# Turning whole strips into two pairs of banks, message and self terms as 64-column products, and the first strips of the next batch in the stage before

## The chip, the core and the metric

The kernel runs on one core of one Trainium2 chip. The metric is the device time in microseconds (us). TensorE (PE) multiplies, VectorE (DVE) and ScalarE (ACT) do the elementwise work, GpSimd (POOL) small vector work, and SyncE (SP) issues most transfers. The engines run side by side, each in its own order, and wait for each other by semaphores.

## What is computed

Eight batches, each with rows `x` (2048 x 64) and a dense matrix `adj` (2048 x 2048), all fp32. Four layers follow each other, each with a layernorm and a ReLU in front and a residual sum behind:

```python
h = max(layernorm(x), 0)
x = x + w_scale * D (0.5*(adj + adj.T) * sigmoid(U @ U.T)) D @ h     # D: 1/sqrt of the row sums
h = max(layernorm(x), 0)
x = x + ((adj + I) @ h) / rowsum(adj + I)                            # MEAN
h = max(layernorm(x), 0)
H = relu(adj @ (h @ Wm0.T) + h @ Ws0.T + b0)                         # CONV0
H = relu(adj @ (H @ Wm1.T) + H @ Ws1.T + b1)                         # CONV1
x = x + adj @ (H @ Wm2.T) + H @ Ws2.T + b2                           # CONV2
h = max(layernorm(x), 0)
x = x + (adj / max(rowsum(adj), 1)) @ h                              # MESSAGES
```

The first layer needs `adj` and its transpose; the five products behind it need the transpose alone as the moving operand.

## The kernel before

**Five products per batch.** The transposed matrix of a batch lies in SBUF as `aT`, 16 tiles of 128 x 2048 (16 MB). Each of MEAN, CONV0, CONV1, CONV2 and MESSAGES is 16 groups (L744). A group (g, m) takes two tiles of `aT` and the half g of their columns; for each tile it issues two products of 64 stationary columns, e = 0 and 1, which write the lower and upper 64 partitions of the bank `pacc[g]`. The two halves run side by side. An fp32 product is two instructions in the trace, so a group is eight, in four pairs. Behind the last group of a half comes its follow-up, at places written out in `FOLLOW`: `fold` (ACT copies the bank), `rows` (PE turns it back, four 128 x 128 transposes, L694; DVE updates `x`), `norm` (a layernorm on DVE, 15 instructions), `turn` (PE turns the normed rows, L705; ACT copies them to `hT`, L471), `msg` (four products of 128 columns with the message weights into half of `strip`, L715; DVE copies them to `stat`, L597) and `self` (one 128-column product with the self weights that opens the sum in `pacc[g]`, L722). Between the convolutions `relu` (ACT) makes `hT` directly from `pacc[g]`.

**The first layer, one batch ahead.** `adj` of the next batch k is worked through in 32 units of 128 x 1024, two to a strip of 128 rows. For each unit SP loads the rows (`nat`, six slots, L329) and the mirror block (`col`, three slots behind the first batch, L320). The step `turned`: PE turns the mirror block in eight 128 x 128 transposes into the two banks `strip` (L656); ACT sums the rows (L426) and copies the turned block out (L436), which then goes to DRAM (`turned_adj`); DVE adds both (L551). The step `sim`: PE makes the logits in two fp16 products of 64 rows, side by side, into `logits` (L672); ACT takes the sigmoid (L445); DVE multiplies and sums (L558). `degree` on POOL makes from a strip's sums the scaled rows `xs`, and `kprod` multiplies the strip into `kacc` (L685, eight instructions in four pairs). From DRAM the turned matrix is loaded into `aT` (the fills) as MESSAGES lets its tiles go. `xnorm` is the layernorm of the next batch's `x`, `coef` its coefficients.

**Order.** `schedule` writes one list of steps, and each engine walks through it in that order. The groups of a batch are slots 0 to 79, and everything else is put behind a slot: `turned` of unit u at `UNIT_AT[u]`, `sim` one later, `kprod` of a strip with a later `sim`. The first batch has no stage before it: its 32 units are the head. `transfers` writes SP's order, and SP waits at the front of its queue for a slot to be free (`strip_turned` for `col`, `k_used` for `nat`, `a_freed` for fills, `x_final` for outs).

**Banks.** Eight in all: `logits` 2, `strip` 2, `kacc` 2, `pacc` 2. `strip` serves turned units and, half by half, turn and msg; PE waits until ACT or DVE has emptied it (`bank_free`). A logits product waits in the body until DVE has multiplied the unit before (`k_ready`).

## Time and profile before

| | us |
|---|---|
| median of 3 runs | 2072.93 (2071.1 to 2073.31) |
| the profiled execution | 2075.74 |
| its span, first to last instruction | 2073.9 |
| TensorE busy in it | 1927.6 (93%) |
| VectorE, ScalarE, GpSimd busy | 1100.9, 851.6, 481.4 |
| mean granted TensorE clock | 0.972 of 2.4 GHz |

Busy is the time in which an engine has at least one instruction under way. PE counts matmuls, and PEld counts the loads of stationary operands, which overlap them; a waiting or starting PE can look busy for the 0.16 us that a product's result needs to come out. The granted clock is 1 or 0.5 at any time. All times are counted from the start of the span.

### The profile page before, as it was taken

Reading aid. Unit: us, or ns where it says so; the run is one execution under the profiler, and the core shown is the slowest. Engines: PE = TensorE matmul, PEld = TensorE weight load, DVE = VectorE, ACT = ScalarE, POOL = GpSimd, SP = SyncE. Lnnn points to the kernel's source line nnn. Section 1 sums busy time; section 2 is a strip of 40 time slices with the busy share of each in tenths; the row PEclk is TensorE's granted clock in tenths of the full one; section 3 lists DMA queues with packets and bytes.
Section 4 is the critical chain, followed back from the end, with each engine's and each line's share of the span. In section 5 each row is a group of like instructions: output and inputs, shape, how many; then the busy total and the mean of one; then the engine's idle time right before and its main releaser. Section 6 shows DMA issues by size and latency. Waiting matters only on the chain.

```text
span 2073.9 us, 26081 instructions
## 1 busy us (share of the span) xinstructions
PE 1927.6 (93%) x9544; PEld 756.9 (36%) x9544; DVE 1100.9 (53%) x1981; ACT 851.6 (41%) x1144; POOL 481.4 (23%) x1416
## 2 busy tenths in 40 slices
PE   5768999999999999999999999999999999999998
PEld 3323433334333333333333334333343334433332
DVE  6657544674456644565445654466544674455302
ACT  5852455135551355423553245523455135550000
POOL 2541233013330133202332123311233112330000
PEclk7988999999999999999999999999999999999999
DMA  7983788868889588795888958887788868877000
GB/s 204 292 251 112 242 290 260 330 218 275 274 275 368 163 289 273 253 396 165 285 271 275 362 188 280 274 309 277 235 289 257 331 220 277 264 237 321 14 1 10
DMA packets 387376, 513.74 MB, mean 248 GB/s; under 512 B 49330, under 2 KB 311474, under 8 KB 372914
## 3 DMA queue, kind: packets, MB, share of 16 engines
q1 hardware_dynamic: 352930, 394.50, 59.0%
q10 hardware_dynamic: 34320, 117.59, 14.2%
q8 instruction: 76, 1.25, 0.2%
q14 instruction: 50, 0.41, 0.1%
HBM read 390.40 MB, written 121.63 MB: 247 GB/s over the span
## 4 chain that ended last, share of the span: by engine, by line
PE 80%; DVE 10%; ACT 4%; issue 3%; DMA 2%; POOL 1%; SPq 0%; ACTq 0%; DVEq 0%; POOLq 0%
PE pacc L744 49%; PE strip L656 10%; PE kacc L685 10%; PE logits L672 3%; PE strip L715 3%; PE pacc L722 2%; ACT col L436 2%; ACT nat L426 1%; DMA nat<-in_adj 1%; PE pacc L694 1%; DVE tmp L510 1%; DVE small L511 1%; DVE small L508 1%; DMA col<-in_adj 1%; DVE stat L509 1%
## 5 line engine op out<-in xcount | busy, mean ns | idle before, releaser
L744 PE MATMUL pacc<-aT,stat 128*64 128x512 f32 x4096 | 961.4, 602 | 14.8 <-DVE stat L522 14.8
L551 DVE TENSOR_TENSOR nat<-nat,col 128x1024 f32<-128x1024 f32 x224 | 274.7, 1226 | 416.6 <-ACT col L436 416.6
L744 PEld LDWEIGHTS pacc<-aT,stat 128*64 128x64 f32 x4096 | 270.0, 137 | 519.7 <-issue 501.7
L558 DVE SCALAR_TENSOR_TENSOR nat<-nat,logits 128x1024 f32<-128x1024 f32 x240 | 293.1, 1221 | 200.3 <-ACT logits L445 199.3
L436 ACT ACTIVATE col<-strip 128x1024 f32<-128x1024 f32 x224 | 228.4, 1020 | 335.7 <-PE strip L656 335.7
L445 ACT ACTIVATE logits<-logits 128x1024 f32<-128x1024 f32 x240 | 242.1, 1009 | 267.1 <-PE logits L672 263.6
L379 POOL TENSOR_TENSOR tiny<-kdeg 128x1 f32<-128x1 f32 x128 | 29.8, 233 | 1266.8 <-DVE nat L558 1266.8
L656 PE MATMUL strip<-ident,col 128*128 128x128 f32 x2048 | 285.5, 283 | 28.3 <-ACT aT L436 22.0
L426 ACT ACTIVATE nat<-nat 128x1024 f32<-128x1024 f32 x256 | 268.7, 1050 | 68.0 <-DVE coef L533 53.1
L656 PEld LDWEIGHTS strip<-ident,col 128*128 128x128 f32 x2048 | 224.5, 143 | 171.5 <-issue 132.4
L685 PE MATMUL kacc<-nat,xs 128*64 128x512 f32 x1024 | 254.7, 619 | 11.0 <-POOL xs L395 11.0
L744 PE MATMUL pacc<-aT,hm 128*64 128x512 f32 x1024 | 251.7, 633 | 6.4 <-issue 6.4
L395 POOL TENSOR_SCALAR xs<-hk,dcol 128x64 f32<-128x64 f32 x128 | 134.9, 1054 | 13.2
L461 ACT ACTIVATE yT<-pacc 128x512 f32<-128x512 f32 x32 | 19.1, 598 | 259.9 <-PE pacc L744 259.9
L744 PEld LDWEIGHTS pacc<-aT,hm 128*64 128x64 f32 x1024 | 71.6, 144 | 140.6 <-issue 140.6
L672 PE MATMUL logits<-uT 64*128 64x512 f16 x480 | 95.3, 394 | 26.6 <-DVE nat L558 24.8
L685 PEld LDWEIGHTS kacc<-nat,xs 128*64 128x64 f32 x1024 | 64.6, 139 | 122.7 <-issue 109.3
L672 PEld LDWEIGHTS logits<-uT 64*128 64x128 f16 x480 | 23.1, 93 | 212.4 <-issue 121.1
L715 PE MATMUL strip<-wT,hT 128*128 128x128 f32 x384 | 59.2, 300 | 30.7 <-ACT col L436 29.9
L597 DVE COPY stat<-strip 128x512 f32<-128x512 f32 x48 | 33.1, 690 | 84.7 <-PE strip L715 84.7
L715 PEld LDWEIGHTS strip<-wT,hT 128*128 128x128 f32 x384 | 49.7, 202 | 57.1 <-ACT col L436 34.9
L551 DVE TENSOR_TENSOR nat<-nat,aT 128x1024 f32<-128x1024 f32 x32 | 39.3, 1227 | 36.4 <-ACT aT L436 36.3
(92 smaller groups left out, 1130.5 us busy)
## 6 DMA issues: line engine op xcount, KB each, us to landing
col<-in_adj SPq DMA_DIRECT2D x256, 512.0 KB, 5.7
nat<-in_adj SPq DMA_DIRECT2D x256, 512.0 KB, 5.8
turned_adj<-col ACTq DMA_DIRECT2D x224, 512.0 KB, 6.3
aT<-turned_adj SPq DMA_DIRECT2D x56, 2048.0 KB, 12.6
xb<-in_x SPq DMA_DIRECT2D x8, 512.0 KB, 8.6
out<-xb SPq DMA_DIRECT2D x16, 256.0 KB, 7.5
aT<-in_L_gnn_U ACTq DMA_DIRECT2D x1, 128.0 KB, 5.7
aT<-in_L_gnn_Wm SPq DMA_DIRECT2D x6, 16.0 KB
```

Source lines behind the costliest of these rows:

```text
L395: nc.gpsimd.tensor_scalar(xs[:, i % 2, :], hk[:, i, :], d, None, ALU.mult).then_inc(dh_ready, 1)
L426: nc.scalar.activation(rows, rows, ACT.Copy, accum_out=rsum[:, u // 2, u % 2:u % 2 + 1])\
L436: nc.scalar.activation(to, strip[:, :], ACT.Copy).then_inc(turned_ready, 1)
L445: nc.scalar.activation(bank[:, :], bank[:, :], ACT.Sigmoid, scale=1.0 / U_SCALE ** 2)\
L551: nc.vector.tensor_tensor(rows, rows, turned_rows, ALU.add).then_inc(sum_ready, 1)
L558: nc.vector.scalar_tensor_tensor(rows, rows, 1.0, sim_bank(k, u)[:, :], ALU.mult, ALU.mult, accum_out=kdeg[:, u // 2, u % 2:u % 2 + 1]).th ...
L656: mm = nc.tensor.transpose(strip[:, j * P:(j + 1) * P], col[:, s, j * P:(j + 1) * P], ident[:, :])
L672: mm = nc.tensor.matmul(sim_bank(k, u)[:, e * CHUNK:(e + 1) * CHUNK], uT[e * C:(e + 1) * C, 0, i * P:(i + 1) * P], uT[e * C:(e + 1) * C, 1 ...
L685: mm = nc.tensor.matmul(kacc[g][e * C:(e + 1) * C, :], xs[:, i % 2, :], tiles_of(rows, e), start=(i == 0), stop=(i == STRIPS - 1))
L715: mm = nc.tensor.matmul(bank[:, j * P:(j + 1) * P], hT[:, g, j * P:(j + 1) * P], wT[:, 2 * (p - CONV0), :], start=True, stop=True)
L722: nc.tensor.matmul(pacc[g][:, :], wT[:, 2 * (p - CONV0) + 1, :], hT[:, g, :], start=True, stop=False, skip_group_check=True)
L744: mm = nc.tensor.matmul(pacc[g][e * C:(e + 1) * C, :], rows[:, t, :], tiles_of(aT[:, t, g * PAIR:(g + 1) * PAIR], e), start=(first and t = ...
```

## The change

Both units of a strip are turned one behind the other, and their logits follow as a pair of steps two slots later. The banks `logits` and `strip` become `units[0]` and `units[1]`: unit u is turned into pair u % 2, copied out, and its logits are written into the same pair, which is free for the next strip once DVE has multiplied. In the head `pacc` is a third such pair. `turn` and `msg` use `pacc[g]` instead; `msg` and `self` are split into two products of 64 columns, and `self` waits for the copy of the messages. The row sums, the sum of both blocks and the multiplication become steps of their own (`sums`, `add`, `mult`). The first two strips of a batch move into MESSAGES and up to MEAN of the stage before (slots -8 and -1), one strip goes into MEAN's follow-up, `xnorm`, `coef` and the norms behind the K product move. For the second batch there are lists of their own. In the head the rows are loaded into tiles of `aT`, three tiles ahead of where the turned block goes, and the turning of U follows two units. The logits' products stay as they were. The diff, cut to its core (left out: the same renames on ACT and DVE, `coef3` in two copies, `coef0` replaced by `dcol`, and semaphores):

```diff
+TILES_AHEAD = NAT // 2
 UNITS, STRIPS = 32, 16
-HEAD_LAG, BODY_LAG = 3, 2
+HEAD_LAG = 4
...
 FOLLOW = {
-    MEAN: [("fold", 0, 11), ("rows", 0, 12), ("norm", 0, 12), ("fold", 1, 15), ("rows", 1, 15), ("turn", 0, 15),
-           ("spare", 0, 15), ("msg", 0, 15), ("self", 0, 15), ("norm", 1, 15), ("turn", 1, 18), ("msg", 1, 19),
-           ("self", 1, 19)],
+    MEAN: [("fold", 0, 11), ("rows", 0, 12), ("norm", 0, 12), ("fold", 1, 15), ("strip", 0, 15), ("rows", 1, 15),
+           ("turn", 0, 15), ("product", 2, 15), ("msg", 0, 15), ("logits", 0, 15), ("self", 0, 15), ("norm", 1, 15),
+           ("vector", 0, 15), ("turn", 1, 18), ("msg", 1, 19), ("product", 1, 19), ("self", 1, 19)],
     CONV0: [("relu", 0, 11), ("msg", 0, 12), ("self", 0, 15), ("relu", 1, 15), ("msg", 1, 17), ("self", 1, 18)],
...
-    MESSAGES: [("fold", 0, 13), ("rows", 0, 14), ("fold", 1, 15), ("rows", 1, 17)],
+    MESSAGES: [("fold", 0, 13), ("rows", 0, 14), ("fold", 1, 15), ("rows", 1, 16)],
 }
...
-UNIT_AT = [1, 4, 7, 9, 17, 20] + [22 + n // 2 * 3 + n % 2 for n in range(26)]
-KPROD_AT = {0: 15, 15: 67}
-SPARE = 1
-XNORM_AT = (1, 4)
-K_ROWS_AT = ((68, 69), (68, 71))
+STRIP_AT = [-8, -1, 8, 15, 21, 25, 28, 32, 36, 39, 43, 46, 50, 54, 57, 61]
+SECOND_STRIP_AT = [-1, 5, 15, 20, 23, 27, 30, 33, 37, 40, 43, 47, 50, 54, 57, 61]
+IN_FOLLOW, SECOND_IN_FOLLOW = 3, 2
+XNORM_AT, SECOND_XNORM_AT = (-13, 28), (2, 28)
+LAST_KPROD_AT = 67
+COEF_AT = 67
+K_FOLD_AT, K_ROWS_AT, K_NORM_AT = 68, 69, (69, 78)
...
+    head = [("sums", 0, 0), ("turned", 0, 0), ("sums", 0, 1), ("turned", 0, 1), ("uturn",)]
     for u in range(UNITS):
-        steps += [("turned", 0, u), ("sim", 0, u)]
...
+        if u > 1:
+            head += [("sums", 0, u), ("turned", 0, u)]
+        if u > 0:
+            head += [("add", 0, u - 1), ("sim", 0, u - 1), ("mult", 0, u - 1)]
+        if u == 2:
+            head.append(("xnorm", 0, 0))
         if u == 9:
...
+            head += [("weights",), ("xnorm", 0, 1)]
         done = u - 1 - HEAD_LAG
         if done >= 0 and done % 2 == 0:
-            steps.append(("kprod", 0, done // 2))
...
+            head.append(("kprod", 0, done // 2))
+    head += [("add", 0, UNITS - 1), ("sim", 0, UNITS - 1), ("mult", 0, UNITS - 1), ("coef", 0)]
+    head += [("kprod", 0, i) for i in range(STRIPS) if 2 * i + 1 + HEAD_LAG > UNITS - 1]
+    head += [(name, 0, K_PRODUCT, g) for name in ("fold", "rows", "norm") for g in range(2)]
...
+        follows = SECOND_IN_FOLLOW if b == 0 else IN_FOLLOW
...
+                to = behind[first + GROUPS * p + at]
+                if name in ("strip", "logits", "vector", "product"):
+                    if k < batches:
+                        to += {"strip": both("turned", k, follows), "logits": both("sim", k, follows),
+                               "vector": both("add", k, follows) + both("mult", k, follows),
+                               "product": [("kprod", k, follows - g)]}[name]
+                else:
+                    to.append((name, b, p + 1 if name in ("msg", "self") else p, g))
         if k < batches:
-            behind[first + SPAN + 1].append(("coef", k))
+            for g in range(2):
+                behind[first + (XNORM_AT if b else SECOND_XNORM_AT)[g]].append(("xnorm", k, g))
+            for i, at in enumerate(STRIP_AT if b else SECOND_STRIP_AT):
+                behind[first + at - 1] += both("sums", k, i)
+                if i != follows:
+                    behind[first + at] += both("turned", k, i)
+                    behind[first + at + 2] += both("add", k, i) + both("sim", k, i) + both("mult", k, i)
+                if i and i - 1 not in (follows - 2, follows - 1):
+                    behind[first + at + 3].append(("kprod", k, i - 1))
+            behind[first + LAST_KPROD_AT].append(("kprod", k, STRIPS - 1))
+            behind[first + COEF_AT].append(("coef", k))
+            for g in range(2):
+                behind[first + K_FOLD_AT].append(("fold", k, K_PRODUCT, g))
+                behind[first + K_ROWS_AT].append(("rows", k, K_PRODUCT, g))
+            for g in range(2):
+                behind[first + K_NORM_AT[g]].append(("norm", k, K_PRODUCT, g))
+    steps = head + [s for n in range(-GROUPS, 0) for s in behind[n]]
...
-    order = [("x", 0)]
+    order = []
     for u in range(UNITS):
         order += [("col", 0, u), ("nat", 0, u)]
+        if u == 1:
+            order.append(("x", 0))
...
-    if batches > 1:
-        order += before_fills(1) + [("col", 1, 3)] + behind_fills(1)
-    for k in range(1, batches):
-        for u in range(5, UNITS):
-            order.append(("col", k, u))
-            if u > 5:
-                order.append(("nat", k, u))
-        fills = [("fill", k, m) for m in range(8)]
-        outs = [("out", k - 1, g) for g in range(2)]
-        if k + 1 < batches:
-            order += before_fills(k + 1) + fills[:7] + [("col", k + 1, 3)] + fills[7:] + behind_fills(k + 1) + outs
-        else:
+    for k in range(1, batches + 1):
+        fills = [("fill", k - 1, m) for m in range(8)] if k > 1 else []
+        outs = [("out", k - 2, g) for g in range(2)] if k > 1 else []
+        if k == batches:
             order += fills + outs
+            break
+        order += [("x", k), ("col", k, 0), ("nat", k, 0), ("col", k, 1), ("nat", k, 1), ("col", k, 2), ("nat", k, 2),
+                  ("nat", k, 3)]
+        order += fills[:2] + [("nat", k, 4), ("nat", k, 5)] + fills[2:4] + [("col", k, 3), ("col", k, 4)] + fills[4:]
+        order += outs[:1] + [("col", k, 5), ("col", k, 6)] + outs[1:] + [("nat", k, 6), ("nat", k, 7)]
+        for u in range(7, UNITS, 2):
+            order += [(name, k, n) for name, n in (("col", u), ("col", u + 1), ("nat", u + 1), ("nat", u + 2))
+                      if n < UNITS]
...
+    def pair_of(k, u):
+        return u % (2 if k else 3)
+    in_pair, held = {}, [None, None, ("uturn",)]
     for s in steps:
-        if s[0] in ("turned", "weights"):
-            in_bank[s] = set(held)
-            held = [s, s]
...
+        if s[0] in ("turned", "sim"):
+            in_pair[s], held[pair_of(*s[1:])] = held[pair_of(*s[1:])], s
+        elif s[0] == "weights":
+            in_pair[s], held[WEIGHTS_PAIR] = held[WEIGHTS_PAIR], s
...
+        def rows_of(k, u):
+            if in_tile(k, u):
+                return aT[:, u // 2 + TILES_AHEAD, u % 2 * PAIR:(u % 2 + 1) * PAIR]
+            return nat[:, nat_slot(k, u), :]
+        def unit_pair(k, u):
+            return units[pair_of(k, u)]
...
-                    if n >= NAT:
+                    if k:
                         sp.wait_ge(k_used, (n - NAT) // 2 + 1)
-                    sp.dma_start(nat[:, nat_slot(k, u), :], adj[k, i * P:(i + 1) * P, h * PAIR:(h + 1) * PAIR])\
-                        .then_inc(nat_loaded[nat_slot(k, u)], 16)
+                    elif i + TILES_AHEAD == T - 2:
+                        sp.wait_ge(u_turned, 4)
+                        sp.wait_ge(weights_turned, 1)
+                    sp.dma_start(rows_of(k, u), adj[k, i * P:(i + 1) * P, h * PAIR:(h + 1) * PAIR])\
+                        .then_inc(tile_loaded[u] if in_tile(k, u) else nat_loaded[nat_slot(k, u)], 16)
...
-                if i == 0:
-                    pool.wait_ge(hk_ready, k * 2 + 2)
+                if i % H == 0:
+                    pool.wait_ge(hk_ready, k * 2 + i // H + 1)
...
+                elif name == "sums":
+                    _, k, u = step
+                    rows = rows_of(k, u)
+                    if u == 0 and k > 0:
+                        act.wait_ge(coef_ready, k)
+                    if in_tile(k, u):
+                        act.wait_ge(tile_loaded[u], 16)
+                    else:
+                        act.wait_ge(nat_loaded[nat_slot(k, u)], 16 * nat_count(k, u))
+                    nc.scalar.activation(rows, rows, ACT.Copy, accum_out=rsum[:, u // 2, u % 2:u % 2 + 1])\
+                        .then_inc(rows_summed, 1)
                 elif name == "turned":
                     _, k, u = step
                     n = k * UNITS + u
-                    rows = nat[:, nat_slot(k, u), :]
-                    if u == 0 and k > 0:
-                        act.wait_ge(coef_ready, k)
-                    act.wait_ge(nat_loaded[nat_slot(k, u)], 16 * nat_count(k, u))
-                    nc.scalar.activation(rows, rows, ACT.Copy, accum_out=rsum[:, u // 2, u % 2:u % 2 + 1])\
-                        .then_inc(rows_summed, 1)
                     act.wait_ge(strip_turned, n + 1)
                     if k == 0:
                         to = aT[:, u // 2, (u % 2) * PAIR:(u % 2 + 1) * PAIR]
+                        if u // 2 >= TILES_AHEAD:
+                            act.wait_ge(k_used, u // 2 - TILES_AHEAD + 1)
                     else:
...
                 elif name == "turned":
                     _, k, u = step
-                    for held in in_bank[step]:
-                        bank_free(held)
+                    unit_pair_free(in_pair[step])
                     s = col_slot(k, u)
...
-                    if k:
-                        pe.wait_ge(k_ready, n)
-                    elif u >= 2:
-                        pe.wait_ge(k_ready, n - 1)
+                    pe.wait_ge(turned_ready, n + 1)
...
-                        mm = nc.tensor.matmul(sim_bank(k, u)[:, e * CHUNK:(e + 1) * CHUNK],
+                        mm = nc.tensor.matmul(unit_pair(k, u)[:, e * CHUNK:(e + 1) * CHUNK],
...
-                    for held in in_bank[step]:
-                        bank_free(held)
-                    bank = strip[:, bank_of[step] * CHUNK:(bank_of[step] + 1) * CHUNK]
                     pe.wait_ge(norm_ready, norm_n["norm", b, p, g])
...
-                        mm = nc.tensor.transpose(bank[:, j * P:(j + 1) * P],
+                        mm = nc.tensor.transpose(pacc[g][:, j * P:(j + 1) * P],
...
                 elif name == "msg":
                     _, b, p, g = step
-                    for held in in_bank[step]:
-                        bank_free(held)
-                    bank = strip[:, bank_of[step] * CHUNK:(bank_of[step] + 1) * CHUNK]
                     pe.wait_ge(hT_ready, hT_n[made(b, p, g)])
                     for j in range(4):
-                        mm = nc.tensor.matmul(bank[:, j * P:(j + 1) * P], hT[:, g, j * P:(j + 1) * P],
-                                              wT[:, 2 * (p - CONV0), :], start=True, stop=True)
+                        for e in range(2):
+                            o = j * P + e * C
+                            mm = nc.tensor.matmul(pacc[g][e * C:(e + 1) * C, j * P:(j + 1) * P], hT[:, g, o:o + C],
+                                                  wT[:, 2 * (p - CONV0), :], start=True, stop=True)
                     mm.then_inc(msg_made, 1)
                 elif name == "self":
                     _, b, p, g = step
-                    pair_free(b, p, g)
-                    pe.wait_ge(hT_ready, hT_n[made(b, p, g)])
-                    nc.tensor.matmul(pacc[g][:, :], wT[:, 2 * (p - CONV0) + 1, :], hT[:, g, :],
-                                     start=True, stop=False, skip_group_check=True)
+                    pe.wait_ge(stat_ready, msg_n["msg", b, p, g])
+                    for e in range(2):
+                        nc.tensor.matmul(pacc[g][e * C:(e + 1) * C, :],
+                                         wT[:, 2 * (p - CONV0) + 1, e * C:(e + 1) * C], hT[:, g, :],
+                                         start=True, stop=False, skip_group_check=True)
```

## Rows read from the trace of the kernel before

**Rows 1.** The page: busy time of TensorE, and the chain that ended last.
```profile
PE 1927.6 (93%) x9544; PEld 756.9 (36%) x9544; DVE 1100.9 (53%) x1981; ACT 851.6 (41%) x1144; POOL 481.4 (23%) x1416
PE 80%; DVE 10%; ACT 4%; issue 3%; DMA 2%; POOL 1%; SPq 0%; ACTq 0%; DVEq 0%; POOLq 0%
```
**Rows 2.** Windows by stage: us, busy by engine, PE clock, DMA share, GB/s.
```profile
0.00:157.05 157.05, 96.63 (x496) 50.41 (x497) 100.43 (x158) 103.88 (x138) 63.36 (x184) 0.84 0.83 247
...
1155.98:1403.57 247.59, 236.80 (x1190) 92.12 (x1188) 136.91 (x246) 105.72 (x142) 59.71 (x176) 0.99 0.81 276
...
1903.16:2073.90 170.74, 160.77 (x738) 56.99 (x734) 36.68 (x87) 8.30 (x13) 0.00 (x0) 0.97 0.12 45
```
**Rows 3.** Timeline of TensorE in one body: start, duration, line, operation.
```profile
1298.96 1.94 PE L744 MATMUL pacc<-aT,stat 128*64 128x512 f32 x8
1300.83 0.39 PE L672 MATMUL logits<-uT 64*128 64x512 f16 x2
1301.15 1.09 PE L656 MATMUL strip<-ident,col 128*128 128x128 f32 x8
1304.29 1.16 PE L715 MATMUL strip<-wT,hT 128*128 128x128 f32 x8 [2.04 <-ACT col L436]
...
1309.33 1.89 PE L744 MATMUL pacc<-aT,stat 128*64 128x512 f32 x8
1311.15 1.09 PE L656 MATMUL strip<-ident,col 128*128 128x128 f32 x8
1312.17 1.94 PE L744 MATMUL pacc<-aT,stat 128*64 128x512 f32 x8
...
1315.29 1.02 PE L722 MATMUL pacc<-hT,wT 128*128 128x512 f32 x2
```
**Rows 4.** Waits of TensorE in the body 1155.98:1403.57: total, times, longest.
```profile
PE strip L715 <- ACT col L436: 4.3, 3, 2.0
PE logits L672 <- DVE nat L558: 3.5, 1, 3.5
PE pacc L744 <- DVE stat L522: 1.9, 1, 1.9
PE strip L705 <- DVE stat L522: 1.1, 1, 1.1
```
**Rows 5.** Timeline of TensorE in that body, behind a long wait and undisturbed.
```profile
1173.19 0.39 PE L672 MATMUL logits<-uT 64*128 64x512 f16 x2 [3.48 <-DVE nat L558]
1173.51 5.35 PE L744 MATMUL pacc<-aT,hm 128*64 128x512 f32 x16
...
1364.07 5.37 PE L744 MATMUL pacc<-aT,stat 128*64 128x512 f32 x24
```
**Rows 6.** The page's groups: busy, mean ns of one, idle before.
```profile
L744 PEld LDWEIGHTS pacc<-aT,stat 128*64 128x64 f32 x4096 | 270.0, 137 | 519.7 <-issue 501.7
L558 DVE SCALAR_TENSOR_TENSOR nat<-nat,logits 128x1024 f32<-128x1024 f32 x240 | 293.1, 1221 | 200.3 <-ACT logits L445 199.3
L436 ACT ACTIVATE col<-strip 128x1024 f32<-128x1024 f32 x224 | 228.4, 1020 | 335.7 <-PE strip L656 335.7
...
L426 ACT ACTIVATE nat<-nat 128x1024 f32<-128x1024 f32 x256 | 268.7, 1050 | 68.0 <-DVE coef L533 53.1
```
**Rows 7.** Windows of the head, columns as in rows 2.
```profile
27.00:43.00 16.00, 9.07 (x34) 4.13 (x33) 9.91 (x14) 7.61 (x12) 8.57 (x22) 0.56 0.10 29
...
100.00:135.00 35.00, 25.02 (x131) 12.28 (x132) 23.16 (x30) 28.40 (x40) 18.66 (x56) 0.90 0.93 290
```
**Rows 8.** Waits of ScalarE in the head.
```profile
ACT nat L426 <- DMA nat<-in_adj: 14.4, 16, 1.7
```
**Rows 9.** Timeline of the head's end.
```profile
151.35 0.69 DVE L508 TENSOR_REDUCE small<-xb 128x8 f32<-128x512 f32 x1
...
156.26 0.69 DVE L522 SCALAR_TENSOR_TENSOR hm<-hm,small 128x512 f32<-128x512 f32 x1
...
157.06 5.32 PE L744 MATMUL pacc<-aT,hm 128*64 128x512 f32 x16 [6.41 <-issue]
```

178 lines of the change are left out of this document (69 added, 109 removed).

## Prediction

> **What bounds the kernel now.** I read the page first: TensorE is busy for 93% of the span, and the chain that ended last lies on it for 80% [rows 1]. So the time is TensorE's instruction stream, and the question is how much of that stream is not arithmetic. The stretches by stage come next [rows 2]: a head of 157.05 us (batch 0 is turned and multiplied, nothing else to do on TensorE, clock 0.84), seven bodies of 247.6 to 251.4 us (mean (1903.16 - 157.05)/7 = 249.4), and a last batch of 170.7 us with nothing of a next batch behind it.
>
> Then TensorE's timeline in one body [rows 3, 5], at full clock. From the runs of x24 and x8 a pair of 64-column products takes (5.37 - 1.94)/8 = 0.429 us, so a group of four pairs takes 1.72. Eight transposes last 1.09 us, of which some 0.16 is latency and 0.11 each is the pace. A logits pair streams 0.21 us. The starts show what is lost when the shape changes. L744 at 1309.33 to L656 at 1311.15 is 1.82 where four pairs are 1.72: 0.10 lost. From L656 to the next L744 it is 1.02 where eight transposes are 0.87: 0.15 lost. The first pair after it is 0.05 late (1.87 for 1.72 + 0.10). **A detour out of the 64-column shape into the 128-column one costs 0.30 us besides its work**; for logits alone it is 0.10 + 0.11 + 0.05 = 0.26, for logits with transposes straight behind 0.41.
>
> I counted such detours in the body that starts at 1155.98: 62, of which 19 are logits alone, 13 logits with a 128-column run behind, 30 others. That is 19 x 0.26 + 13 x 0.41 + 30 x 0.30 = 19.3 us. The work itself: 384 pairs x 0.429 = 164.7; 296 transposes x 0.109 = 32.3; 48 message products x 0.11 = 5.3; 12 self products x 0.43 (two last 1.02, of which 0.59 is one [rows 3]) = 5.2; 32 logits pairs x 0.215 = 6.9; together 214.4. 247.6 - 214.4 - 19.3 leaves 13.9 us. The waits of that body name 10.8 of them [rows 4]: messages wait for a turned strip to leave the shared banks (4.3), logits for VectorE (3.5), the MESSAGES groups and the turn for a layernorm (1.9, 1.1). Behind the long one 16 products take 5.35 us where four pairs more than x8 would make it 3.65, so 1.7 go to the lower clock [rows 5]. In the mean body this rest is 15.7 us.
>
> **The change, part by part.** (a) *Strips turned whole.* With pairs of banks by unit, both units of a strip are turned in one run of 16 transposes and both logits follow two groups later in one run. A body then has 15 runs of a strip alone, one that the strip in MEAN's follow-up shares with rows 1 and turn 0, and seven of rows or turn (MEAN rows 0, turn 1, CONV2 rows 0 and 1, both K rows as one, MESSAGES rows 0 and 1), 23 in all, and 16 of logits: 23 x 0.30 + 16 x 0.26 = 11.1 us against 19.3. (b) *Messages and self terms in 64 columns* make no detour, which is in the same count. So (a) and (b) give 8.2 us a body.
>
> Not shown by the trace is a 64-column message pair of 128 columns. A pair streams as one 128-column product does, 0.11 us. Its two weight loads run side by side (137 ns each [rows 6], and hidden under 0.43 us now). Hidden as the 128-column loads of transposes are, the cost is nil; unhidden it is 8 x 0.14 = 1.1 us per call, 6.6 per body, 53 in all. It can't be below nil by more than the 0.02 of the run's pace. I take nil, the nearer row being the transposes, and keep 53 for the range. The self term stays two pairs, 0.86 us for 0.86.
>
> For instruction overhead, a logits run of x2 lasts 0.39 us, which is one such product's own duration, so the second of a pair starts within 0.01 us of the first [rows 3]. The Trainium skill (TensorE: Matmul & The Clock Gate, "Wait — 56ns, not 53.3ns?") states that without hardware decode the sequencer needs about 62 ns per MATMUL. By that rule a message pair would take 124 ns, the 48 calls 6 us more, and the time would be 1918; the trace speaks against it here.
>
> (c) *New waits.* Messages no longer ask for strip banks, so their 4.3 us go. The self term now waits for the copy of its messages (0.69 us and two hand-offs). At slot 17 a group of 1.72 us lies between, at 12 three groups, in MEAN the logits run of 0.69: I put 0.4 us a body. Queued behind the waiting self term is all of TensorE, so without that cover it would be 0.9 each, 5 us a body. Turning a strip now waits for the product (L558) of the strip before. That one's chain after its logits is two sigmoids of 1.01, one product of 1.22 for the first bank pair, about 2.7 us, against a group and a kprod, 3.4 us, on TensorE where strips are three slots apart. It holds, with 0.7 us to spare.
>
> (d) *Layernorms moved.* The xnorm at slots 1 and 4 sat on VectorE in front of the product that freed the logits bank. At -13 and 28 it sits where the banks can wait. Counted from the end of group 25, VectorE starts the one at 28 after 9.7 us and ends it after 15.3 (5.6 us, as from 151.35 to 156.95 in the head [rows 9]), the strip's first product ends at 19.0, and its banks are wanted at 21.0. The wait of 3.5 and its 1.7 us of low clock go. (e) *First strips in MESSAGES.* Strip 0 goes to slot -8, which thins out the rest to 3.6 slots a strip. At CONV2's end 16 transposes, one more logits run and a kprod lie between rows 0 and the first MESSAGES group. By my count TensorE arrives 9.6 us after the rows, VectorE needs the rest of a product, the rows and a layernorm, 7.7: the 1.9 goes. The 1.1 at the turn stays, since a kprod there is merely exchanged for the strip. MESSAGES' rows 0 on VectorE falls behind strip 0's products, and rows 1 behind K's second norm, and both end a microsecond or two before MEAN wants their banks.
>
> So of the 14 to 16 us of waits I leave 3.5: the turn 1.1, the self terms 0.4, 2 for what hand sums miss. Bounds: 1.5 and 11. A body is then 214.4 + 11.1 + 3.5 = 229, seven 1603 instead of 1746: **143 us**.
>
> (f) *Queues.* SP gets fills between rows and columns, outs between columns; outs now can hold up rows of strip 3, needed some 14 slots later. Per body the DMA engines are busy 0.81 x 247.6 = 200 us [rows 2]; of 229 that is 0.87. The tile sums issued earlier on ScalarE cost no more than now (about 1.05 us each [rows 6]); ScalarE (105.7 us) and VectorE (136.9) are busy 46 and 60% of 229. POOL's wait per half of hk, the second coef3 and the dropped coef0 cost nothing.
>
> (g) *Head.* In 27 to 43 us the DMA engines stand nearly still (share 0.10) because six row slots wait for kprod; afterwards the head runs at 0.93 and 290 GB/s, and ScalarE has waited 14.4 us for rows [rows 7, 8]. With rows loaded into tiles of aT this hole closes: 0.9 x 16 = 14 us. ScalarE's three passes of 1.05 + 1.02 + about 1.0 are 32 x 3.0 = 96 us plus 9 at the start and 7 for uT, weights and tables, 112, so it does not take the bound before 121. The tail (layernorm of half 0 to 156.95, groups from 157.06 [rows 9]) loses the coef behind it but pays the second rows, two passes of 0.69, before that layernorm, 1.4 us, and batch 1's first strip runs ahead of MEAN, some 2 us that are in the body's count. Bounds: nothing, 20. Value: 14, to 143.
>
> (h) *Last batch.* Ten detours go (3.0), a self term now follows its copy instead of covering it (0.9): 168.2 for 170.7, bounds 1 and 5.
>
> **The sum.** 143 + 1603 + 168.2 = 1914 span, plus 1.84 of the profiled execution (2075.74 against its span 2073.9) = 1916. The median of the runs shown is 2.8 us under the profiled execution: 1913. I state 1912.
>
> **Rivals.** *Loads show*: message pairs pay their loads and self terms partly their copies, 53 us: 1965. For it: no row has such small 64-column pairs in fp32. Against: transposes hide larger loads at 0.11. *Columns come late*: only three column slots, and now two are wanted at once. The second has one strip period (9.6 us at three slots) less issue; a strip is 3.15 MB, and 68 MB took 200 us busy, so 9.2 us of DMA. One microsecond missing per strip is 7 x 16 = 112: 2025. Against: the body now turns two units per three slots just as densely and names no column wait. *Slower*: the two pairs chain strips together. The place is L656 waiting for L558 of the strip before; slack 0.7 us at three slots. Once ScalarE (sums of both units ahead of both copies) and VectorE run late by more than about 2.2 us per strip, TensorE waits 1.5 at each of 112 strips, 168 us, and behind one wait in ten loses 1.7 to the clock, 19: 2099. It decides above (2073 - 1912)/112 = 1.4 us per strip. *Waits remain*: detours fall as counted but new waits of 4 us a body appear, 28, and the head gains half, 7: 1948.
>
> **Chances.** Forecast (1885 to 1935) 0.55; waits remain 0.18; loads show 0.11; columns late 0.09; slower 0.06; 0.01 that all cancels. From these I give 1885 to 1970 as the range. Measurement tells 0.2%, some 4 us: faster 0.93, same 0.01, slower 0.06.
>
> **What would show it.** Detours per body about 39; 16 transposes in one run at 0.11; no L656 or message wait for ScalarE; L744 to L744 across messages without the 0.10; bodies of 229; DMA without the hole at 27 us and groups from 143. Message calls of 2 us, or self terms waiting over 1 us, show (b) and (c) wrong; L656 waiting for DMA or VectorE, or PEclk below 0.97 in the bodies, shows (a), (e) wrong. A body over 236 makes the prediction wrong.

## The result, and the profile after

The changed kernel takes 1978.5 us in the median of 4 runs (1976.98 to 1981.02) beside 2072.6 for the kernel before: a ratio of 0.955, 95% interval 0.953 to 0.957. The prediction said 1912, within 1885 to 1970. The profiled execution took 1976.98 us, its span 1975.2. The lines of its page that answer to [rows 1] and [rows 6], with TensorE's transposes (L679) added:

```profile
PE 1853.6 (94%) x10024; PEld 761.4 (39%) x10024; DVE 1082.4 (55%) x1981; ACT 847.6 (43%) x1144; POOL 464.4 (24%) x1416
...
PE 76%; DMA 14%; DVE 5%; issue 2%; POOL 1%; ACT 1%; DVEq 0%; POOLq 0%; ACTq 0%
...
L679 PE MATMUL unit<-ident,col 128*128 128x128 f32 x1968 | 257.4, 284 | 66.3 <-DMA col<-in_adj 58.2
```

DMA had 2% of the chain that ended last and has 14% now. TensorE stands idle for 66.3 us in front of transposes, and 58.2 of them are ended by the arrival of a column block. Windows by stage, columns as in [rows 2]: the head, the fourth body, the last batch.

```profile
0.00:141.13 141.13, 95.53 (x513) 51.33 (x513) 100.44 (x165) 105.96 (x144) 73.48 (x184) 0.86 0.98 293
859.79:1098.03 238.24, 228.79 (x1249) 93.48 (x1248) 134.42 (x246) 105.42 (x142) 55.19 (x176) 0.99 0.84 287
1805.52:1975.20 169.68, 158.02 (x798) 56.57 (x794) 40.64 (x97) 8.30 (x13) 0.00 (x0) 0.97 0.12 46
```

The head came to 141.1 us (143 predicted) and the last batch to 169.7 (168.2). The seven bodies together take 1805.52 - 141.13 = 1664.4, where 1603 was predicted. So the whole miss, 61 us, lies in the bodies: five of 238.1 to 240.0, one of 240.6 (the first, which turns 17 strips and not 16) and one of 230.0 (the last, which turns 14). TensorE's waits in the fourth body, to set against [rows 4]:

```profile
PE unit L679 <- DMA col<-in_adj: 8.2, 2, 6.0
PE pacc L722 <- DVE stat L544: 1.0, 1, 1.0
PE pacc L738 <- DVE stat L624: 0.3, 1, 0.3
```

The four waits of [rows 4] are gone but for the 1.0 at the turn, which the prediction kept. Two new ones stand there, both for a column block: 6.0 us near the body's start and 2.1 at its very end, at 1097.04. The same pair shows in TensorE's timeline around the body's start (start, duration, line, operation), where the short wait is the one that ends the third body; further on it shows how long the small products take:

```profile
839.80 1.97 PE L679 MATMUL unit<-ident,col 128*128 128x128 f32 x16
...
858.80 1.06 PE L679 MATMUL unit<-ident,col 128*128 128x128 f32 x8 [2.42 <-DMA col<-in_adj]
...
885.65 1.94 PE L679 MATMUL unit<-ident,col 128*128 128x128 f32 x8 [6.01 <-DMA col<-in_adj]
887.52 5.01 PE L761 MATMUL pacc<-aT,hm 128*64 128x512 f32 x14
...
908.62 1.04 PE L731 MATMUL pacc<-wT,hT 128*64 128x128 f32 x16
...
910.53 1.08 PE L738 MATMUL pacc<-hT,wT 128*64 128x512 f32 x4 [0.32 <-DVE stat L624]
```

The first wait is in front of the second unit of strip 1 (slot -1), the second in front of the second unit of strip 2 (slot 8). Behind the long one eight transposes last 1.94 us and not 1.09, and seven pairs of products 5.01 where 7 x 0.429 and the latency make 3.2: 2.6 us more at the lower clock (granted 0.50 from 885 to 890 us). What SP's queue did meanwhile (x2 is two transfers; the time runs to the last one's issue and holds the wait between them):

```profile
840.92 12.85 SPq L340 DMA_DIRECT2D col<-in_adj  x2
853.88 4.53 SPq L372 DMA_DIRECT2D aT<-turned_adj  x4
858.46 0.48 SPq L378 DMA_DIRECT2D out<-xb  x1
858.98 23.35 SPq L340 DMA_DIRECT2D col<-in_adj  x2
```

The two blocks that come late are column 3, issued at 840.92, and column 5, issued at 858.98 behind four fills and a store. Column 3 could not be asked for sooner: its place in SBUF is that of column 0, whose transposes start at 839.80 (the first eight of the x16). The DMA view of the second moment names column 5's way (size, median us from issue to landing):

```profile
col<-in_adj SPq DMA_DIRECT2D x1, 512.0 KB, 26.5
```

So column 5 lands at 885.5, and its transposes start at 885.65. Over the whole run the page's median for a column block is 7.6 us. Asked for column 3 alone, the view says 17.7. The windows of the stretch in which the tiles are filled, of the kernel after and then of the kernel before, whose fifth batch starts at 1155.98 (the last two columns are the DMA share and GB/s):

```profile
840.00:890.00 50.00, 41.56 (x206) 16.70 (x206) 23.71 (x47) 15.35 (x20) 5.61 (x22) 0.94 1.04 394
890.00:1050.00 160.00, 158.71 (x904) 66.11 (x902) 85.29 (x137) 82.35 (x111) 42.77 (x136) 1.00 0.77 246
```

```profile
1103.00:1130.00 27.00, 25.05 (x118) 9.02 (x116) 16.13 (x31) 8.04 (x11) 7.50 (x22) 0.94 0.70 230
1130.00:1156.00 26.00, 26.00 (x126) 8.86 (x124) 16.95 (x48) 1.68 (x3) 0.00 (x0) 1.00 0.97 395
1156.00:1180.00 24.00, 20.52 (x100) 7.86 (x98) 16.27 (x42) 7.88 (x12) 0.00 (x0) 0.93 1.03 401
1180.00:1210.00 30.00, 28.91 (x144) 10.79 (x144) 22.35 (x47) 8.69 (x12) 7.81 (x22) 1.00 0.37 108
```

This is the view that the prediction lacked. The DMA engines were already full for 50 us around the start of a batch, and busy for a third of the 30 us behind. The stage's mean of 0.81 [rows 2] hides both. Before, the full stretch held two strips, with columns 0 to 2 loaded ahead of it; only column 3 was asked for and needed inside it, and it had 22.8 us (issued at 1161.08, its transposes at 1183.88). The change puts three strips there (slots -8, -1 and 8). Column 3 now has some 15 us until TensorE is ready for it and takes 17.7, column 5 has some 21 and takes 26.5.

### The profile page after: what moved, and what is told of

It is laid out like the page before. It is cut to its first block, busy times and chain, and to the rows that moved or that the text cites. A ratio compares the mean times of both kernels' runs of the same rounds, so it can differ in the third digit from the quotient of the medians.

```text
span 1975.2 us, 26943 instructions
## 1 busy us (share of the span) xinstructions
PE 1853.6 (94%) x10024; PEld 761.4 (39%) x10024; DVE 1082.4 (55%) x1981; ACT 847.6 (43%) x1144; POOL 464.4 (24%) x1416
## 4 chain that ended last, share of the span: by engine, by line
PE 76%; DMA 14%; DVE 5%; issue 2%; POOL 1%; ACT 1%; DVEq 0%; POOLq 0%; ACTq 0%
PE pacc L761 47%; DMA col<-in_adj 13%; PE kacc L705 10%; PE unit L679 10%; PE unit L692 3%; PE pacc L738 2%; PE pacc L731 2%; PE pacc L714 1%; PE pacc L722 0%; DVE tmp L532 0%; DVE small L533 0%; PE kacc L714 0%; DMA aT<-in_L_gnn_U 0%; DVE small L530 0%; ACT unit L475 0%
## 5 line engine op out<-in xcount | busy, mean ns | idle before, releaser
L466 ACT ACTIVATE col<-unit 128x1024 f32<-128x1024 f32 x224 | 229.5, 1025 | 425.8 <-PE unit L679 377.9
L586 DVE SCALAR_TENSOR_TENSOR nat<-nat,unit 128x1024 f32<-128x1024 f32 x228 | 269.4, 1218 | 171.1 <-ACT unit L475 171.0
L475 ACT ACTIVATE unit<-unit 128x1024 f32<-128x1024 f32 x246 | 238.0, 1006 | 257.8 <-PE unit L692 257.8
L679 PE MATMUL unit<-ident,col 128*128 128x128 f32 x1968 | 257.4, 284 | 66.3 <-DMA col<-in_adj 58.2
L679 PEld LDWEIGHTS unit<-ident,col 128*128 128x128 f32 x1968 | 221.4, 145 | 171.7 <-issue 131.7
L692 PE MATMUL unit<-uT 64*128 64x512 f16 x492 | 77.2, 385 | 2.6 <-issue 2.6
L409 POOL TENSOR_SCALAR tiny<-tiny 128x1 f32<-128x1 f32 x128 | 70.5, 551 | 14.0
L418 POOL TENSOR_SCALAR xs<-hk,dcol 128x64 f32<-128x64 f32 x128 | 62.6, 489 | 13.2
L731 PEld LDWEIGHTS pacc<-wT,hT 128*64 128x64 f32 x768 | 45.2, 137 | 27.8 <-issue 26.8
L738 PE MATMUL pacc<-hT,wT 128*64 128x512 f32 x192 | 50.7, 607 | 4.4 <-DVE stat L624 4.4
## 6 DMA issues: line engine op xcount, KB each, us to landing
xb<-in_x SPq DMA_DIRECT2D x8, 512.0 KB, 11.2
```

What stands on the lines that cost most here:

```text
L409: then(nc.gpsimd.tensor_scalar(q, r, r, v, ALU.mult, ALU.mult))
L466: nc.scalar.activation(to, unit_pair(k, u)[:, :], ACT.Copy).then_inc(turned_ready, 1)
L475: nc.scalar.activation(bank[:, :], bank[:, :], ACT.Sigmoid, scale=1.0 / U_SCALE ** 2)\
L586: nc.vector.scalar_tensor_tensor(rows, rows, 1.0, unit_pair(k, u)[:, :], ALU.mult, ALU.mult, accum_out=kdeg[:, u // 2, u % 2:u % 2 + 1]).t ...
L679: mm = nc.tensor.transpose(unit_pair(k, u)[:, j * P:(j + 1) * P], col[:, s, j * P:(j + 1) * P], ident[:, :])
L692: mm = nc.tensor.matmul(unit_pair(k, u)[:, e * CHUNK:(e + 1) * CHUNK], uT[e * C:(e + 1) * C, 0, i * P:(i + 1) * P], uT[e * C:(e + 1) * C, ...
```

## The experiments

Two theories stood at the outset. *Late columns*: everything of the forecast holds but the two waits and the clock behind them. *The work is dearer*: the 64-column messages or the detours cost more than counted, and the waits only cover it. The fills are counted from 0, as are column blocks and strips; body times are those of the profiled executions.

**Half the fills (e3_halffill).** Each fill brings one of its two tiles, so half of the transposed matrix is left out from the second batch on; TensorE's work is the same.

```diff
-sp.dma_start(aT[:, 2 * m:2 * m + 2, :], turned[k, 2 * m:2 * m + 2, :, :].rearrange("t p n -> p t n"))
+sp.dma_start(aT[:, 2 * m:2 * m + 1, :], turned[k, 2 * m:2 * m + 1, :, :].rearrange("t p n -> p t n"))
```

> The changed kernel with each fill loading one of its two tiles; the other tile keeps the matrix of the batch before, so this part of the transposed matrix is left out. Order and slots stay as they are. Theory (backlog of fills): the backlog ahead of blocks 3 and 5 falls by half, 5 and 10 us, both waits of L679 for columns go, the time is about 7 x 9.9 = 69 us less, 1910. Rival (slots): no column is asked for earlier, 1978; only a wait for a fill would go, and there is none.

Measured: 1912.05 us (1911.42 to 1912.12), bodies of 227.0 to 227.4 between a first of 237.9 and a last of 222.3. The waits of its fourth body, all of them, and the window that answers to 840 to 890 above (against the body's start it lies 4 us earlier):

```profile
PE pacc L722 <- DVE stat L544: 1.0, 1, 1.0
PE pacc L738 <- DVE stat L624: 0.3, 1, 0.3
```

```profile
814.00:864.00 50.00, 50.00 (x260) 19.64 (x262) 30.28 (x62) 17.12 (x22) 5.61 (x22) 1.00 0.88 302
```

Both column waits are gone. The body's own terms, 214.4 + 11.1 and these 1.3, make 226.8. Set against the changed kernel, 11.2 us of a body (238.2 - 227.0) are the 8.2 of waits and 3.0 of lower clock. The work is what the prediction said; *the work is dearer* falls. So does the expectation's rival in its plain form: with the same slots and the same order of loads, the blocks are in time once the links have room. That the time equals the forecast's 1912 to the microsecond is partly luck: the first body is 9 us over 229, the six others 2 to 7 under it, the head 2 over 143.

**Column 5 one step earlier in SP's order (e1_col5).**

```diff
-... fills[4:] + outs[:1] + [("col", k, 5), ("col", k, 6)] + outs[1:] ...
+... fills[4:6] + [("col", k, 5)] + fills[6:] + outs[:1] + [("col", k, 6)] + outs[1:] ...
```

> The changed kernel with SP's order altered at one place: the load of column block 5 goes between fill 5 and fill 6 instead of behind fill 7 and the first out. Theory (the block stands in the DMA rings behind four fills of 2 MB, some 20 us, and is wanted before they are through): it lands 8 to 10 us earlier, the wait of L679 for it near slot 8 (6.0 us in the body read, and 1.7 us of low clock behind) goes in all seven bodies, and the time falls by 7 x 7.9 = 55 us to about 1923. Rival (three column slots are too few, the block is asked for too late whatever stands ahead of it): slot and moment of asking are the same, so the time stays at 1978. Second rival (the fills then come late instead): L761 waits for fill 6 or 7 in MEAN by as much, about 1978 again.

Measured: 1938.4 us (1934.8 to 1942.8), 40 us less where 55 were expected, with bodies of 229.9 to 231.3 between a first of 241.6 and a last of 224.0. The wait at slot 8 is gone, the one before strip 1 is left (2.3 us, with the clock behind it).

**Columns 3 and 5 both earlier (e2_col35).** As e1_col5, with column 3 between fills 2 and 3.

```diff
-... fills[2:4] + [("col", k, 3), ("col", k, 4)] + fills[4:6] ...
+... fills[2:3] + [("col", k, 3)] + fills[3:4] + [("col", k, 4)] + fills[4:6] ...
```

> As the run before, and besides column block 3 goes between fill 2 and fill 3, and block 4 behind fill 3. Theory: the wait of L679 near slot 79 (2.4 us in the body read) goes too, one fill being 5 us: 7 x 2.4 = 17 us more, about 1906 to 1910. Rival slots: 1978. Rival fills late: fill 3 is asked for 3 us later and L761 waits for it in MEAN, so no gain over the run before or a loss of up to 15 us.

Measured: 1951.5 us, 13 more than e1_col5, as the rival of late fills said. No body waits for a column any more; the whole run now waits for fills:

```profile
PE pacc L761 <- DMA aT<-turned_adj: 23.2, 9, 3.9
```

**Strip 1 two slots later instead (e9_strip1).** Column 5 between fills 6 and 7.

```diff
-STRIP_AT = [-8, -1, 8, ...      XNORM_AT, SECOND_XNORM_AT = (-13, 28), (2, 28)
+STRIP_AT = [-8, 1, 8, ...       XNORM_AT, SECOND_XNORM_AT = (-13, 28), (2, 33)
```

> Column block 5 loaded between fills 6 and 7, column 6 behind the first store; strip 1's second unit asked for at slot 1 and no longer at slot -1; the second xnorm back in front of strip 15's neighbours, at slot 33 and not 28, so that body 0's turn no longer meets the unfinished product. Theory (both waits for a column block are only a matter of the time between its issue and its strip): e1_col5 at 1938 still had 2.5 us of wait and 1.3 us of low clock before strip 1's second unit in each of six bodies (-20) and 4 us in body 0: 1913 to 1918. Rival (what is moved earlier only delays the fills and the other column by as much): fill 7 is late for the groups, or column 5, and it stays at 1930 to 1940 or above.

Measured: 1932.2 us (1929.2 to 1936.9), ratio to the kernel before 0.933 (0.932 to 0.934), the best complete kernel of this study. The first body falls from the 241.6 of e1_col5 to 229.5: its wait of 4.0 us for the product behind the layernorm and one of 2.7 for a column are gone, with the clock behind them, and the transposes of one strip (some 2 us) now stand in the next body. The other bodies lie at 231.5 to 232.2 (the last at 227.9), as the rival said: the wait has moved from strip 1 to strip 2. The fourth body:

```profile
PE unit L679 <- DMA col<-in_adj: 2.6, 1, 2.6
```

**Both (e12_both).** As e9_strip1, with column 5 where e1_col5 has it.

> As e9_strip1 (strip 1 at slot 1, second xnorm at slot 33), with column block 5 between fills 5 and 6, where e1_col5 has it. Theory (the time from a block's landing to its strip is all that counts: in e9_strip1 column 5 lands at 859.2 us against a strip due about 857, in e1_col5 it is issued a fill earlier and no longer late): the 2.6 us of wait and about 1.7 us of low clock in each of seven bodies go, 1932 - 7 x 4 = 1904, within 1900 to 1912, bodies at 227.5. Rival (the links are full for the whole of this stretch, and something else of it is late instead, fills 6 and 7 or column 3): bodies stay at 230 to 232 with the wait in another row, 1925 to 1935.

Measured: 1942.4 us (1940.9 to 1948.5), ten more than e9_strip1. The theory missed, the rival held. The fourth body has no column wait, but one for a fill:

```profile
PE pacc L761 <- DMA aT<-turned_adj: 3.8, 1, 3.8
```

**Strip 2 later (e13_strip2), the output's stores later (e14_outs).** Both from e9_strip1.

```diff
-STRIP_AT = [-8, 1, 8, 15, 21, ...          # e13_strip2
+STRIP_AT = [-8, 1, 10, 16, 21, ...
...
-... fills[7:] + outs[:1] + [("col", k, 6)] + outs[1:] + [("nat", k, 6), ...     # e14_outs
+... fills[7:] + [("col", k, 6), ("nat", k, 6), ...        and outs behind ("nat", k, 11)
```

> As e9_strip1 (1932), with strip 2 at slot 10 and not 8, and strip 3 at 16 and not 15; the order of the loads unchanged. Theory (the links are full while the tiles are filled, and a strip put behind the stretch waits for nothing): e9_strip1's bodies have one wait of 2.6 us, column block 5 landing at 859.2 for a strip due about 857, and some 1.7 us of low clock behind it; two slots are some 6 us, so all of it goes: seven bodies at 227.5, 1932 - 7 x 4 = 1904, within 1900 to 1910. Rival (an order with later strips pushes the strips behind them against each other, since the columns' five slots come free one strip at a time): a wait for the columns of strips 3 and 4 takes its place and the time stays between 1922 and 1935.

> As e9_strip1 (1932), with the output's two stores (0.5 MB) behind the loads of row half 12 of the next batch and not between the last fill and row half 6. Theory (the volume makes the loads late): the stores are issued behind column 5, so column 5 itself gains nothing from it, and the fills ahead of it neither; only column 6 and rows 6 and 7 land 1.3 us earlier: 1930 to 1933, the wait of 2.6 us in a body unchanged. Rival (the stores, which start before column 5 has landed, share its way): column 5 lands up to 1.3 us sooner, the wait falls to about 1.3 us in each of seven bodies, 1920 to 1925.

Measured: e13_strip2 1977.4 us, e14_outs 1934.1 (1934.0 to 1937.4). The first missed both expectations (the second of which also counts five column slots, where a body has three). The wait for columns is gone there, but its fourth body has these:

```profile
PE unit L679 <- DVE nat L586: 6.3, 1, 6.3
PE pacc L761 <- DMA aT<-turned_adj: 2.9, 1, 2.9
```

At slot 12 strip 2's sums and products stand on VectorE behind the layernorm of MEAN's first half. Its timeline shows the update of `x` and that layernorm from 884.81 to 893.3 and the strip's sums and products only behind it, and TensorE's next strip waits for the bank pair until 896.9. The slot of a strip is thus tied on one side by the loads and on the other by VectorE. e14_outs shows that half a megabyte behind column 5 is worth nothing: its fourth body waits 3.2 us for the column, e9_strip1's 2.6.

**The late block by itself (e5_actcol, e11_fill2k).** e5_actcol gives columns 3 and 5 to ScalarE's queue. e11_fill2k is the same with each fill as four transfers with rows of 2 KB instead of one with rows of 8 KB.

```diff
+                        if u in (0, 2):                     # ScalarE, behind its store of unit u
+                            v = u + COL
+                            act.dma_start(col[:, col_slot(k, v), :]...)
...
+                    for c in range(0, N, CHUNK):            # e11_fill2k alone
+                        sp.dma_start(aT[:, 2 * m:2 * m + 2, c:c + CHUNK], turned[k, ..., c:c + CHUNK]...)
```

> The changed kernel with column blocks 3 and 5 of each later batch issued by ScalarE, behind its store of units 0 and 2, instead of by SP behind the fills. Theory (what makes them late is the queue of fills ahead of them in SP's rings, not the bandwidth and not the slots): on the other ring they land in 9 to 12 us like the stores there, both waits of L679 for columns go, 7 x 9.9 = 69 us less less what the fills lose to them, between 1910 and 1925. Rival (bandwidth alone: SP's and ScalarE's transfers share the same 16 engines): the fills become late by what the blocks gain, L761 waits for fills as in the run with blocks 3 and 5 moved, 1938 to 1950. Rival (slots): 1978.

> As e5_actcol (columns 3 and 5 issued from ScalarE's queue), with each fill as four DMAs whose rows are 2 KB and not 8 KB. Theory (each DMA engine takes turns between queues row by row, so a column block, of 512 B rows, waits behind a long row each time): column 5 lands within 12 us of its issue and not 25, the waits for columns fall from 5.9 us in a body to under 2, and the time is below 1935 unless the fills become slow by it, which would show as waits of the groups for turned_adj. Rival (all of them only share the bandwidth): column 5 still takes 20 to 25 us, and the time stays at 1955 to 1965.

Measured: e5_actcol 1959.8 us (1957.6 to 1961.6), outside all three of its expected ranges, e11_fill2k 1985.3 (1983.3 to 1987.8). The moment of column 5's issue in each, e5_actcol first:

```profile
turned_adj<-col ACTq DMA_DIRECT2D x1, 512.0 KB, 8.0
col<-in_adj ACTq DMA_DIRECT2D x1, 512.0 KB, 25.2
```

```profile
aT<-turned_adj SPq DMA_DIRECT2D x2, 512.0 KB, 9.6
turned_adj<-col ACTq DMA_DIRECT2D x1, 512.0 KB, 7.0
col<-in_adj ACTq DMA_DIRECT2D x1, 512.0 KB, 13.2
```

On ScalarE's queue, with no fill ahead of it, the block takes 25.2 us, while a store of as many bytes issued 0.36 us before it on the same queue takes 8.0. A place in SP's queue is therefore not what delays it. The store goes in 128 rows of 4 KB, the block in 1024 rows of 512 B, 64 on each of 16 DMA engines. An estimate: if an engine takes a row of each queue in turn, every 512 B wait for one 8 KB row, 0.33 us at the 25 GB/s that an engine has of some 400, and 64 turns make 22 us. With fill rows of 2 KB the block's time halved. But the same working gives some 4 us for the store (8 rows on each engine) and 7 us for the block beside 2 KB rows, where 8.0 and 13.2 were measured, so a row for a row is not the whole of it. The Trainium skill (DMA: Bandwidth & Descriptors, "Queues, rings and completion order") says that an engine goes round between queues at packet granularity. The two runs agree with that in kind; how many rows a turn holds they don't show.

But the time did not fall with it. e11_fill2k hardly waits for columns (8.5 us in the whole run against 42.7 in e5_actcol), and waits for tiles instead:

```profile
PE pacc L767 <- DMA aT<-turned_adj: 43.6, 13, 4.7
...
PE unit L685 <- DMA col<-in_adj: 8.5, 7, 5.5
```

**The parts of the forecast that were right: messages, detours, layernorm, head.** e4_msg128 makes messages and self terms as 128-column products again:

```diff
-for e in range(2):
-    o = j * P + e * C
-    mm = nc.tensor.matmul(pacc[g][e * C:(e + 1) * C, j * P:(j + 1) * P], hT[:, g, o:o + C], ...)
+mm = nc.tensor.matmul(pacc[g][:, j * P:(j + 1) * P], hT[:, g, j * P:(j + 1) * P], ...)
```

> The changed kernel with messages and self terms as 128-column products again (banks, waits and order as changed). Theory (a detour out of the 64-column shape costs 0.30 us, small 64-column pairs themselves cost nothing over 128-column products): CONV0 has two detours more and logits joined by 128-column runs, CONV1 and CONV2 four more each, 3.2 us a batch, 25 us in all, about 2003. Rival (small pairs pay their weight loads, 6.6 us a batch): the 53 us that they cost come back and outweigh the detours, about 1950. Rival (a change of shape costs nothing by itself): 1978.

Measured: 2009.4 us, bodies longer by 2.4 to 4.7 us (3.5 in the mean), the last batch by 4.5. Its body has 47 detours, 8 more, and in three places logits join 128-column work within one. The column waits differ between the two kernels as well, by up to 2.3 us in a body, so body times give the price only roughly. The starts give it cleanly: from the group in front of CONV0's second messages to the one behind their self term it is 5.22 us in the changed kernel (917.27 to 922.49) and 5.88 in this one (930.25 to 936.13), 0.33 for each of two detours.

e6_units, with half fills, turns 15 strips unit by unit:

```diff
-behind[first + at] += both("turned", k, i)
-behind[first + at + 2] += both("add", k, i) + both("sim", k, i) + both("mult", k, i)
+for e in range(2):
+    behind[first + at + e].append(("turned", k, 2 * i + e))
+    behind[first + at + 1 + e] += [(name, k, 2 * i + e) for name in ("add", "sim", "mult")]
```

> The kernel with half fills, and 15 of the 16 strips worked unit by unit again: unit 0 turned behind slot at, its logits and unit 1's turning behind at+1, unit 1's logits behind at+2 (banks, waits and all else as changed; half of the fills' matrix is left out as there). Theory (each detour costs what the rows said: 0.30 + 0.41 + 0.26 against 0.30 + 0.26 per strip): 0.41 x 15 = 6.2 us a body, 43 in all, about 1955. Rival (a detour costs nothing on the path, the gain came from waits that the new banks removed): 1912. Rival (pairing whole strips also caused bank waits which now go): below 1940.

Measured: 1950.6 us against 1912.05 of e3_halffill, bodies of 233.0 against 227.05: 6.0 us.

e8_xnorm, also with half fills, puts the first layernorm of the next batch back (`XNORM_AT` from (-13, 28) to (1, 28)):

> The kernel with half fills, and the first half's xnorm of batches 2 to 7 back at slot 1 of MEAN from slot -13. Theory (the layernorm on VectorE stood in front of a product that something waits for): it again stands in front of strip 1's products, and now GpSimd needs its rows for strip 0's scaling, so kprod 0 behind slot 2 waits some 4 us with 1.7 of low clock behind it: 6 x 5.7 = 34 us, about 1946. Rival (the wait of 3.5 us went with the single logits bank, wherever the layernorm stands): 1912.

Measured: 1962.9 us, bodies of 235.6, 8.5 more than e3_halffill; expected was 5.7. The mechanism is the expected one. A body of it has one new wait, for the scaled rows on POOL. In the fourth body the strip's own sums were ready at 850.7 us, but the layernorm on VectorE, which stands behind another one there, ends at 866.2, and POOL starts the scaling at 866.35:

```profile
PE kacc L705 <- POOL xs L418: 6.6, 1, 6.6
```

e7_slots loads the head's rows into the six slots again; e10_slots_lag3 is the same with the head's products one step closer behind the turns (`HEAD_LAG` 3 for 4). The waits that go with the place of the rows change as well (left out here).

```diff
-    IN_TILES = UNITS - NAT
+    IN_TILES = 0
```

> The changed kernel with the head's rows loaded into the six slots again instead of tiles of aT. Theory (the hole of the DMA engines at 27 to 43 us came from rows waiting for slots, and set the head's length): the hole is back, groups start about 14 us later, at 158 us, and the time is about 1992. Rival (the head is bound by ScalarE or by the new order and the tiles bring nothing): 1978.

> The head's rows in six slots, as in e7_slots, but with the head's products 3 strips behind the turns and not 4. Theory (the six slots are freed by products that run a lag behind, so a lag of 4 strips with six slots leaves the loads only two slots ahead): the head ends near the time of before, groups from about 158 us, and the whole is 1978.5 + 13 = 1992 at most. Rival (the head's order itself needs all the rows to be loaded ahead, whatever the lag): the groups start near 214 us again, and the whole is 2047.

Measured: 2047.5 and 2013.5 us, and the first group at 214.3 and 176.8 us where the changed kernel has 141.1. The windows to set beside [rows 7], of the changed kernel, e7_slots and e10_slots_lag3:

```profile
27.00:43.00 16.00, 11.06 (x51) 5.33 (x52) 12.28 (x22) 9.20 (x14) 7.39 (x16) 0.66 1.12 330
```

```profile
27.00:43.00 16.00, 6.79 (x28) 3.40 (x28) 10.90 (x22) 6.25 (x9) 7.27 (x17) 0.68 0.19 56
```

```profile
27.00:43.00 16.00, 9.38 (x46) 4.10 (x46) 11.78 (x23) 7.35 (x10) 5.99 (x16) 0.76 0.38 120
```

e7_slots missed what was expected; e10_slots_lag3 came between the theory's number and the rival's: with six slots the head of the change costs 36 us at a lag of 3 and 73 at a lag of 4. Of the 73, 37 go with the lag. The kernel before, with six slots, a lag of 3 and the old order, has its first group at 157.06, so 20 more go with the new order of the head, and 16 are what the change gained over it; which step of that order costs the 20, no run tells.

## Why the prediction missed

- **Detours, (a) and (b): right.** In the trace after, a body has 39 (23 runs of 128-column work, 16 of logits). e6_units, where no body waits for a column, has 53, 15 of them with logits and 128-column work joined, and pays 6.0 us; by the prediction's three prices it is 6.0 too. In e4_msg128 a detour costs 0.33 by the starts, near 0.30.
- **Message pairs, (b): right.** Sixteen instructions last 1.04 us, 0.11 a pair with 0.16 of latency; the loads don't show. *Loads show* (1965) is refuted. The Trainium skill (TensorE: Matmul & The Clock Gate, "Wait — 56ns, not 53.3ns?") gives 62 ns per MATMUL for a sequencer without hardware decode; by it a pair would take 0.124 and the sixteen 1.15. That bound is not met here, and no run shows whether hardware decode is on.
- **New waits, (c): right in size.** Self terms wait 0.3 us in a body, against 0.4. No strip in a body waits for the product of the one before, except in the first (4.0 us in front of L679, for L586), where the second layernorm at slot 28 stands ahead of a strip's products; e9_strip1 ends it.
- **Layernorms, (d): right in the time, in part argued.** The wait of 3.5 is gone. e8_xnorm shows 8.5 us in a body for the first one's old place in the new order, where the prediction had 5.2 for the old order, but by another wait (POOL's rows, not the logits' bank). So the layernorm has to stand early; whether the old wait went with its move or with the second bank pair is not shown.
- **First strips in MESSAGES, (e): the step that failed.** The part counted TensorE's and VectorE's time around the rows, and there it held (the wait of 1.9 in front of MESSAGES' groups is gone). It put the transfers that go with the strips at nothing, without a reason. Columns 3 and 5 must now land before slots -1 and 8, inside the 50 us in which the links carry 394 GB/s. That costs 8.2 us of waits and 3.0 of clock in a body.
- **Queues, (f): the same failure.** "Of 229 that is 0.87" is a mean of a full and an empty stretch, and outs and fills among the columns were costed at nothing. Without it the time is e3_halffill's 1912, with the luck said there.
- **Residual.** "2 for what hand sums miss" was 0.3 in the bodies of e3_halffill. What came besides work and detours is 238.2 - 214.4 - 11.1 = 12.7 us, past the bound of 11 as well.
- **Head, (g), and last batch, (h): right in size.** 141.1 against 143 (141.1 to 145.8 in the runs that share its code), with the hole in the transfers closed. But the 14 us were the price of the slots in the old order; in the new one the slots cost 36 or 73, and the prediction put the new order and the longer lag at nothing. That the sum came out is in part luck. 169.7 against 168.2, where two waits of self terms sum to 1.8 us.
- **Rivals.** *Columns come late* had the right cause in the wrong place: a strip period too short, 7 us per strip, 16 times. The periods of three slots hold everywhere; two blocks of 32 are late, where the fills run, for 61 us and not 112. *Waits remain* had neither the size (4 us a body, where the mean body came out 8.8 over the forecast) nor the head, which gained in full. The chain of pairs, *Slower*, did not decide; the trace shows it once, in e13_strip2.

What ties the waits together is that the stretch is full: the fills' volume halved ends all of them (e3_halffill), and each move of a load in it exchanges one wait for another (e1_col5, e2_col35, e9_strip1, e12_both, e11_fill2k: 1938, 1951, 1932, 1942, 1985). About 1932 is what orders reached here; an order that gets nearer to 1912 was not found, and that there is none is not shown. Nor did any run give the column blocks more than three slots: column 3 is issued as soon as column 0's slot is free, and with a fourth slot it could be asked for before the fills. So the full links are one condition of the miss, shown by e3_halffill; whether the number of slots is the other stays open.

## What to carry to other kernels

When a change moves work in time, read the DMA share in windows of 20 to 50 us around the new place, and give each moved step its loads and the landing time that loads have there (18 and 27 us here against a median of 7.6), not the mean of the stage. If the share is near 1 there, putting one load ahead only picks which wait you get; less volume or a later consumer helps, and the later consumer needs its place on the other engines as well. To see how much of a forecast was right, take the suspected volume away in a kernel that leaves work out: one run showed the body's work and detours (225.5) to be exact to 0.3 us.

## What was not expected of the hardware

- A transfer's landing time under full load depends on its rows: 25.2 us for 512 KB in rows of 512 B, 8.0 for 512 KB in rows of 4 KB, same queue, issued 0.36 us apart.
- Fills as four transfers with rows of 2 KB halve the time of a small-row transfer beside them (13.2 us for 25.2), yet the whole kernel is 25 us slower by it (1985.3 for 1959.8), waiting for fills.
- The links moved 394 GB/s in the mean of 50 us, 425 in the best ten (870 to 880), all between HBM and SBUF. The Trainium skill (DMA: Bandwidth & Descriptors, "Where 436 GB/s comes from") puts the ports' ceiling at 435, with which this agrees. Its about 358 for the HBM side is a stack's rate divided by two cores; with one core at work the measured rate is above that.
